# Two further steps of the weight ternarization after each head of the first two query blocks

### What is the reference?

```python
xn  = layernorm(x)                                  # x: (2048, 1024) a core
# attention: 16 heads of 64, one shared k/v head, 2 null keys, causal mask
q, k  = l2norm(layernorm(xn) @ Wq), l2norm(xn @ Wk)
attn  = softmax(mask(q @ concat(null_k, k).T * 8)) @ concat(null_v, v) @ Wout
# feed-forward with ternary weights, 4096 wide
def quantize(W):
    gamma = mean(abs(W))                            # over the whole matrix
    return clip(round(W / (gamma + 1e-5)), -1, 1)
ffn = relu(xn @ quantize(W1).T + b1) @ quantize(W2).T + b2
out = x + attn + ffn
```

### What does the change do?

After each head of the blocks 0 and 1, and after the three preparation steps there, two further steps of the ternarization list are emitted. The list itself and its order stay as they are.

```diff
@@ -954,6 +954,8 @@
                 if si < len(steps_next):
                     steps_next[si]()
                     si += 1
+            if B4 < 2:
+                run_quant(2)
 
         while si < len(steps_next):
             steps_next[si]()
```

### Where does the old version spend its time?

The page is one execution under the profiler, slowest core; times in us unless marked ns, Lnnn a source line. Parts: engine busy times, 40 slices in busy tenths (PEclk is TensorE's granted clock), DMA queues, the critical chain, the costliest instruction groups (busy, mean ns, idle before and its releaser), DMA issues.

```text
span 1960.3 us, 20092 instructions; the slowest of 8 cores (1934.4 to 1960.3 us)
## 1 busy us (share of the span) xinstructions
PE 1532.3 (78%) x5544; PEld 573.3 (29%) x5609; DVE 582.5 (30%) x1744; ACT 551.6 (28%) x995; POOL 146.3 (7%) x217
## 2 busy tenths in 40 slices
PE   0225777786889888898998991698889888988986
PEld 0112222222222222232333230343334343433432
DVE  1453665444443544444344430100100010011000
ACT  0001333333344344455765550021002101200210
POOL 2000000000000101011011110000000000000000
PEclk9765655555665776787999776599689979977998
DMA  4123454454343433445555547202231222123123
GB/s 110 45 54 102 136 147 145 122 151 124 94 98 99 99 89 96 103 113 119 118 124 117 111 102 225 66 33 76 65 107 54 81 92 76 43 92 102 42 72 118
DMA packets 184492, 194.20 MB, mean 99 GB/s; under 512 B 114590, under 2 KB 152480, under 8 KB 183360
## 3 DMA queue, kind: packets, MB, share of 16 engines
q10 hardware_dynamic: 42336, 97.00, 16.1%
q1 hardware_dynamic: 126240, 51.40, 11.9%
q0 software_dynamic: 15808, 44.52, 8.5%
HBM read 139.26 MB, written 29.49 MB: 86 GB/s over the span
## 4 chain that ended last, share of the span: by engine, by line
PE 46%; DMA 30%; DVE 12%; issue 7%; ACT 2%; POOL 1%; ACTq 1%; DVEq 0%; SPq 0%; POOLq 0%
PE psim L1129 11%; DMA wtout<-wqbf 9%; PE psim L1153 6%; PE pwork L1153 6%; PE pav L899 4%; DMA wstage<-W 3%; DMA w2qt<-wtout 3%; PE psim L1044 3%; PE pwork L865 3%; PE psim L818 3%; DMA ktok<-kvT_sb 3%; DMA xnTg<-xnt 2%; DMA xbufB<-x 2%; DVE qtmp L749 2%; DVE qhat L764 2%
## 5 line engine op out<-in xcount | busy, mean ns | idle before, releaser
L831 ACT ACTIVATE attnT<-psim,negC 128x512 bf16<-128x512 f32 (+3 forms) x507 | 298.3, 624 | 292.0 <-PE psim L818 105.5
L899 PE MATMUL pav<-attnT,v_sb 128*64 128x512 bf16 (+3 forms) x640 | 287.6, 453 | 31.7 <-DVE outunT L917 31.7
L1144 ACT ACTIVATE h1full<-psim,b_sb 128x512 bf16<-128x512 f32 x128 | 86.7, 687 | 627.5 <-PE psim L1129 557.8
L818 PE MATMUL psim<-qhatT,khsT 64*128 64x512 bf16 (+3 forms) x507 | 219.0, 432 | 44.5 <-ACT attnT L831 28.5
L1129 PE MATMUL psim<-xnTg,W1B 128*128 128x512 bf16 x1003 | 238.7, 379 | 17.9 <-ACT h1full L1144 16.8
L865 PE MATMUL pwork<-attnT,dind 128*2 128x512 bf16 (+3 forms) x640 | 186.1, 457 | 0.0
L1153 PE MATMUL psim<-w2ring,h1full 128*128 128x512 bf16 x497 | 164.9, 414 | 9.8 <-DMA w2ring<-w2qt 7.2
L1153 PE MATMUL pwork<-w2ring,h1full 128*128 128x512 bf16 x503 | 166.7, 414 | 0.5
L517 DVE SCALAR_TENSOR_TENSOR wqbf<-qsc,wstage 128x512 bf16<-128x512 f32 x128 | 88.4, 691 | 230.4 <-DMA wtout<-wqbf 224.2
L1179 DVE SCALAR_TENSOR_TENSOR y_sb<-psim,xbufB 128x512 f32<-128x512 f32 x16 | 11.1, 692 | 486.8 <-PE psim L1153 447.1
L1129 PEld LDWEIGHTS psim<-xnTg,W1B 128*128 128x128 bf16 x1024 | 99.0, 98 | 140.2 <-issue 23.1
(11 more groups left out here) (142 smaller groups left out, 1185.8 us busy)
## 6 DMA issues: line engine op xcount, KB each, us to landing
wstage<-W ACTq DMA_DIRECT2D x128, 512.0 KB, 4.1
w2ring<-w2qt SPq DMA_DIRECT2D x32, 512.0 KB, 3.6
w2ring<-w2qt ACTq DMA_DIRECT2D x32, 512.0 KB, 3.4
xbufA<-x POOLq DMA_DIRECT2D x16, 512.0 KB, 5.1
w1qt<-wtout POOLq DMA_DIRECT2D x32, 256.0 KB, 3.2
w2qt<-wtout POOLq DMA_DIRECT2D x32, 256.0 KB, 3.2
xbufB<-x POOLq DMA_DIRECT2D x32, 256.0 KB, 3.5
wstage<-Wq ACTq DMA_DIRECT2D x8, 512.0 KB, 4.3
```

The source lines that it names most:

```text
L818: cc=cc, po=po: tt.matmul(ring_ap2(slot, 0, 128, 0, w), khsT[po:po + 64, c * 128:(c + 1) * 128], qhatT[po:po + 64, bp, cc, j0 * 128:j0 * 1 ...
L831: ts_=ts_: s.activation(attnT[:, ts_, c, j0 * 128:j0 * 128 + w], ring_ap2(slot, 0, 128, 0, w), AF.Exp, bias=negC[:, 0:1]),
L899: w=w: t.matmul(pav[po:po + 64, j0 * 128:j0 * 128 + w], v_sb[:, c, :], attnT[:, ts_, c, j0 * 128:j0 * 128 + w], start=(c == 0), stop=False ...
L1144: s.activation(h1full[:, fc, 0:TW], PM1[rot][:, 0:TW], AF.Relu, bias=b1_sb[:, fc:fc + 1]),
```

### What were the times without the change?

| what | value |
|---|---|
| time, median of 2 runs | 1965.11 us (1963.6 to 1966.62) |
| time of the profiled execution | 1961.92 us |
| its span | 1960.3 us (cores: 1934.4 to 1960.3) |
| TensorE matmuls busy | 1532.3 us, 78% |
| VectorE busy | 582.5 us, 30% |
| ScalarE busy | 551.6 us, 28% |
| chain that ended last, by engine | PE 46%, DMA 30%, DVE 12%, issue 7% |
| attention part ends, second part starts its loads | about 1189 us |

### What did the forecast say?

The prediction took TensorE to pace the stretch of block 3 that loses steps, and short waits to pace blocks 0 and 1, which gain them. Its terms, 21 - 21 + 14 - 10 = +4 us, gave 1970 us, range 1945 to 1996.

### Did it help?

The kernel now needs 2.6% more time.

The changed kernel took 2015.19 us (median of 11 runs, 2007.18 to 2026.98); the kernel before, run beside it, 1966.21 us (median of 10). The ratio is 1.0259, with a 95% interval of 1.0227 to 1.0291: slower, by about 50 us. The profiled execution has a span of 2004.9 us.

What follows compares the result with a forecast made beforehand.

Steps and rivals of the forecast that it cites:

- +21 us in block 0: Block 0: 16 arriving pieces of pass 1 are 42 us at 2.7 us each; half lengthens the block, 21 us.
- -21 us: Block 1: it loses the same 16 pieces of pass 1 and gets those 21 us back.
- +14 us in block 1: Block 1: 8 arriving pieces of pass 2, some 3.5 us of VectorE each; half lengthens the block, 14 us.
- -10 us in block 3: Block 3: the last four heads lose their steps; fewer waits, a better clock and the ending store gain 10 us.
- half of it on the path: Block 0: half of the added pieces' 42 us counts, as they are emitted where ScalarE has no exponentials to take.
- half of VectorE's 3.5 us: Block 1: each arriving piece of pass 2 takes some 3.5 us of VectorE, of which half was counted.
- 5 us of waits: Block 3, last four heads: without waits for the ternarization they save 7% of about 67 us, 5 us.
- up to 8 us if the clock held: Block 3, last four heads: TensorE's clock holding at 0.93 saves up to 8 us more.
- 1 us at the end: Block 3: the store that ends the part, about 1 us, counted within the 10 us of gain.
- The rival that the prediction named: ScalarE, blocked behind added loads, delays block 0 by 42 us; block 1 returns few; near 2010 us. Slower by over 2%: 0.13.
- the whole 42 us: Block 0: the 16 added pieces of pass 1 at 2.7 us each, all of it delaying the block.
- the forecast of +4: Whole kernel: 21 - 21 + 14 - 10 = +4 us, so no change that matters; 0.80 for within 2%.

### Why was the prediction wrong?

The forecast was 1970 us, no change that matters, as a sum of four terms: +21 us in block 0, -21 us and +14 us in block 1, -10 us in block 3. Measured were 2015.19 us, 1.0259 times the kernel before.

**The main cause.** The 16 load-and-sum pieces of pass 1 that moved into block 0 made it 52.5 us longer (mean of the eight cores: 341.3 to 393.8 us), 3.3 us each. They run through two buffers: a load (4.1 us) may start only after the sum (1.2 us) two pieces earlier, and VectorE, which works in order, stands at the next sum until the load has landed, with the preparation of the next block's q, k and v behind it. Its idle time before the sums of block 0 rose from 22.8 to 62.0 us, and the 16 sums themselves add 19.5 us. With four buffers, the same work and the same order, the change cost 14.7 us in block 0 in place of 52.5; with the steps added in block 0 alone, block 0 was as long as with the whole change, and the kernel took 2009.45 us. The Trainium skill, page "DMA: Bandwidth & Descriptors", section "Rules for kernel authors", says to issue a DMA early and wait on it late, so that its fixed cost is overlapped. The four buffers agree: of 52.5 us in block 0, 37.8 go once a load may start earlier.

**The step that failed: "half of it on the path" in block 0.** The forecast priced a piece at (4.1 + 1.2) / 2 = 2.7 us and put half of it on the path, 21 us for the 16, since ScalarE has no exponentials to take at a head's end. All of it was on the path, and more. Up to the last preparation step, 12 added pieces cost 41.6 us, 3.5 us each. Before the change the sums came there in groups of two, both loads had landed, and there was next to no wait (at most 1.0 us on any core); with a third sum in the group two buffers no longer suffice, and each of the 12 waits 2.2 to 4.8 us for its load. The 2.7 us are the pace of a loop that runs all the time, and this is another cost; that the two are not far apart is luck. It was the right price for the last 4 added pieces, behind the preparation, where the loop already set the pace (sums 2.1 to 2.9 us apart before the change): they cost 10.8 us, 2.7 us each. ScalarE's being free was no reason for a half: with the loads issued from SyncE's queue, so that ScalarE is not held in front of them, the change still cost 44.0 us in block 0. SyncE's queue is held there instead, but VectorE's waits for what that queue delivers did not grow with the change.

**Block 1 gives the pieces back, and gets others: the halving was wrong here too.** Block 1 came out at +7.6 us, forecast was -7. With the steps in block 0 alone, block 1 was 254.1 us long; with the whole change, which brings four more pieces of pass 2 into it, 265.7 us. That is 2.9 us a piece, where the forecast had half of VectorE's 3.5 us. If all eight arriving pieces cost that, they are 23 us in place of 14, and the 16 pieces of pass 1 that left gave back about 16 us in place of 21; this is an estimate, since the price was not the same everywhere (with the steps in block 1 alone, four pieces of pass 2 more, and the sums of pass 1 closer together, made it 22.6 us longer). VectorE's waits for the transposing DMA in block 1 rose from 30.1 to 46.6 us, but they are not the price of the arriving pieces: with the steps in block 0 alone they were already 45.5 us, while block 1 was shorter than before. What holds the block there stays open.

**Block 3's gain: about right.** Forecast were 5 us of waits, up to 8 us if the clock held, and 1 us at the end, counted as 10. Block 3 became 6.4 us shorter in the mean of the eight cores, 5.5 us of it in the last four heads (60.3 to 54.8 us); with four buffers the change gave back 8.4 us there, and with SyncE's queue 8.7 us. The forecast took its 67 us for these heads from the slowest core, which was the longest of the eight. The clock did as hoped on five cores only: they took 52.2 us at a granted clock of 1.00 (2.4 GHz), the three others 59.2 us at 0.85 to 0.86.

**The rival that the prediction named was the outcome, for a partly different reason.** It was said that block 0 might be delayed by the whole 42 us and block 1 give back only a few of them, near 2010 us, since ScalarE is blocked in order behind each load. The time was 2015 us. Block 1 did give back about 16 us by the estimate above, and the delay came without ScalarE being blocked as well; the waits that account for it are VectorE's.

The measured sum: +52.5 + 7.6 - 0.8 - 6.4 = +52.9 us to the end of the attention part, and -3.1 us in the second part, together the 50 us of the timed runs. Of the 45.8 us that the forecast of +4 lacked, 31.5 lie in block 0, 14.6 in block 1 and 3.6 in block 3; block 2 and the second part take 3.9 off.

### What carries over to other kernels?

Before background steps are moved into a stretch that looks idle, count how many of them follow each other without other work of their engine in between, and hold that against the buffers of their loop. Up to the number of buffers the loads land while the engine does its other work, and the trace shows no wait; so the absence of waits before the change, and low busy shares (VectorE was busy only about half of block 0), do not say that one more step is cheap. Here the third sum behind two buffers cost 3.5 us. Where the loop already sets the pace, a step costs its full turn, here 2.7 us. The cheap remedy is distance, not place: two more buffers of 4 KB a partition in pass 1 made the kernel before 1.8% faster (1941.12 us), while the move made it 2.6% slower.

Read the blocks on several cores. The two slowest cores alone gave block 3 a gain of 17.1 us; the mean of eight is 6.4.

### What did the runs show that was not expected?

- Issuing the loads from another engine's queue moved the wait instead of removing it: ScalarE's waits for sums in block 0 left the list of its long waits (32 us in the kernel before), SyncE's queue waited for sums instead (93.5 us), and ScalarE's waits for VectorE's preparation work and for the scores grew. The kernel without the change even became a little slower by it (1.0033, 1.0006 to 1.0060).
- The gain of the four buffers, without the change, lies mostly in block 1, the second of the four: it went from 258.1 to 239.5 us (mean of eight cores), and VectorE's waits for weights there from 28.8 to 7.0 us. Block 1 has four pieces of pass 1 a head, more than two buffers hold. Block 0, with two a head, gained only 5.1 us, although ScalarE's waits for sums there went from 29.1 us to under 1 us.
- The last four heads after the change are the same work on every core, with no ternarization beside it, and still take two different times: 52.2 us at a granted clock of 1.00 on five cores, 59.2 us at 0.85 to 0.86 on three, with TensorE 95 and 96% busy. Nor do the steps by themselves bring the lower clock: before the change, with steps, stretches of 50 us late in block 3 had 0.80 to 0.97 at 88 to 99% busy. The busy share does not tell the clock, and what set it on each core is not shown.
